# Loading the first unit tile by tile, splitting layer 2's first step, and moving layer 3's sums to ScalarE in a cross-network kernel

## What was changed

There are four parts. For unit 0 the first group is loaded by four transfers of one tile, each with a semaphore of its own, layer 1 is done in four steps of one tile, the later groups are issued as earlier tiles land, and all 16 tiles of layer 2 are made by VectorE. Half of unit 0's stores and the load of the base indices go to ScalarE's queue. Layer 2's first step of four tiles becomes two of two tiles, in every unit, and GpSimd's first tile is contracted before the single-tile step. The sums of layer 3 are made by ScalarE, with 32 activations of 16 elements a partition for each unit that write out their accumulator; the last unit's stay on VectorE.

```diff
+def pool_tiles(layer, u):
+    return () if (layer, u) == (2, 0) else (5, 6, 7)
+def steps_of(layer, u):
+    if layer == 1:
+        return ((0, 1), (1, 1), (2, 1), (3, 1)) if u == 0 else ((0, 4),)
+    if layer == 2:
+        return (0, 2), (2, 2), (4, 4 if u == 0 else 1), (8, 4), (12, 2), (14, 2)
+    return (0, 4), (4, 1), (8, 4), (12, 4)
+def order_of(layer, u):
+    if not pool_tiles(layer, u):
+        return [("step", i) for i in range(len(steps_of(layer, u)))]
+    if layer == 2:
+        return [("step", 0), ("step", 1), ("pool", 0), ("step", 2), ("pool", 1), ("pool", 2),
+                ("step", 3), ("step", 4), ("step", 5)]
+    return [("step", 0), ("step", 1), ("pool", 0), ("pool", 1), ("step", 2), ("pool", 2), ("step", 3)]
...
-            sp.dma_start(base_sb[:, :, :], base).then_inc(ids_in, 16)
...
-            store(0)
+            sp.wait_ge(turned, 1)
+            store(sp, 0, 0)
             load_first(0)
-            for g in range(GROUPS):
-                load(0, g)
+            for t in range(G):
+                load(0, t, 1, tile_in[t])
+            sp.wait_ge(tile_in[1], 16)
+            load_group(0, 1)
+            sp.wait_ge(tile_in[3], 16)
+            load_group(0, 2)
+            sp.wait_ge(*loaded(0, G))
+            load_group(0, 3)
...
-                for i in range(len(STEPS_2)):
+                for i in range(len(steps_of(2, u))):
                     multiply(2, u, i, x1)
-                    if u == 0 and i == 0:
+                    if u == 0 and i == 2:
                         turn(1)
-                    if i == 2:
-                        if u == 0:
-                            sum_d(0, 0)
-                        else:
-                            sum_d(u - 1, 2)
+                if u == 0:
+                    sum_d(0, 0)
...
+            def sum_3(u):
+                act.wait_ge(relu_ready[2], u + 1)
+                kept = relu_out[2][:, :].rearrange("p (e b d) -> p b e d", e=2, d=D // 2)
+                for b in range(S // 2):
+                    last = nc.scalar.activation(kept[:, b, :, :], kept[:, b, :, :], ACT.Copy,
+                                                accum_out=z[:, 2, u * 32 + b:u * 32 + b + 1])
+                last.then_inc(summed[2], 1)
...
+            act.dma_start(base_sb[:, :, :], base).then_inc(ids_in, 16)
...
+            act.wait_ge(turned, 1)
+            store(act, 0, 1)
             base_tile(0)
...
                 after_3(u)
+                if u + 1 < UNITS:
+                    sum_3(u)
```

More of the change, by code:

```diff
@@ L27 @@
 BASE_ROW = M - 1
[L31 to L34, removed]
 POOL_SLOTS = 4
-ORDER_2 = (("step", 0), ("step", 1), ("pool", 0), ("pool", 1), ("step", 2), ("pool", 2), ("step", 3), ("step", 4))
-ORDER_3 = (("step", 0), ("step", 1), ("pool", 0), ("pool", 1), ("step", 2), ("pool", 2), ("step", 3))
 AHEAD = 5
 MIDDLE = 11
-def in_order():
-    yield from ((1, 0, i) for i in range(len(STEPS_1)))
+def pool_tiles(layer, u):
+    return () if (layer, u) == (2, 0) else (5, 6, 7)
@@ L45, in in_order, with stages @@
+def stages():
+    yield 1, 0
     for u in range(UNITS):
-        yield from ((2, u, i) for i in range(len(STEPS_2)))
+        yield 2, u
         if u + 1 < UNITS:
-            yield from ((1, u + 1, i) for i in range(len(STEPS_1)))
-        yield from ((3, u, i) for i in range(len(STEPS_3)))
+            yield 1, u + 1
+        yield 3, u
 def places():
[L55 to L64, removed]
@@ L65, in places @@
-    return out
-PLACES = places()
-def made(layer, u, i=-1):
[L72 to L82, removed]
+    out, owner, at, made, number, pool = {}, [0] * RING, 0, 0, 0, {}
+    for layer, u in stages():
+        for i, (_, count) in enumerate(steps_of(layer, u)):
+            if at + count > RING:
+                at = 0
+            out[layer, u, i] = number, at, max(owner[at:at + count]), made + count
+            for k in range(count):
+                made += 1
+                owner[at + k] = made
+            at += count
+            number += 1
+        if layer > 1:
+            for i in range(len(pool_tiles(layer, u))):
+                pool[layer, u, i] = len(pool)
@@ L85, in build, with used @@
+    return out, pool
+PLACES, POOL_PLACES = places()
+def made(layer, u, i=-1):
+    return PLACES[layer, u, i % len(steps_of(layer, u))][0] + 1
+def used(layer, u):
+    return PLACES[layer, u, len(steps_of(layer, u)) - 1][3]
 def build(nc, ids, base, table, dense_t, w1a, w1b, wsq, w2, w3, wt1, bt1, wt2, bt2, wt3, out):
@@ L156, in build @@
         first_in = sem("first_in")
+        tile_in = [sem(f"tile_in{t}") for t in range(G)]
         spread_in = [sem(f"spread_in{i}") for i in range(BUFFERS)]
@@ L174, in loaded, with store @@
         def loaded(u, t):
+            if u == 0 and t < G:
+                return tile_in[t], 16
             q = GROUPS * u + t // G
-            return spread_in[q % BUFFERS], 16 * (q // BUFFERS + 1)
+            return spread_in[q % BUFFERS], 16 * (q // BUFFERS + (q % BUFFERS > 0))
+        def store(engine, u, f):
+            times = 3 - f
+            for g in range(2):
+                for c in range(2):
+                    to = scratch[u, J * f, g * BLK + c * (BLK // 2)]
+                    to = bass.AP(tensor=to.tensor, offset=to.offset, ap=[[N, J], [M * N, times], [1, BLK // 2]])
+                    at0 = 64 * f + 32 * g + 16 * c
+                    src = xt[u % 2][at0:at0 + J, :].rearrange("p (a n) -> p a n", a=1)
+                    engine.dma_start(to, src.to_broadcast([J, times, BLK // 2])).then_inc(scratch_in[u % 2], 16)
         def to_h1(t, g):
@@ L191, in _ @@
         def _(sp):
[L192 to L203, removed]
             def load_first(u):
@@ L211, in load_first, with load, load_group @@
                 sp.dma_start(first[:, :], src).then_inc(first_in, 16)
-            def load(u, g):
+            def load(u, t, count, landed):
+                src = scratch[u, t, :]
+                src = bass.AP(tensor=src.tensor, offset=src.offset, ap=[[N, RUN], [8 * N, STEP], [N, count], [1, N]])
+                sp.dma_start(tiles(u, t, count), src).then_inc(landed, 16)
+            def load_group(u, g):
                 sp.wait_ge(scratch_in[u % 2], 128 * (u // 2 + 1))
-                src = scratch[u, G * g, :]
-                src = bass.AP(tensor=src.tensor, offset=src.offset, ap=[[N, RUN], [8 * N, STEP], [N, G], [1, N]])
-                sp.dma_start(tiles(u, G * g, G), src).then_inc(loaded(u, G * g)[0], 16)
+                load(u, G * g, G, loaded(u, G * g)[0])
             for f in range(F):
@@ L225, in _ @@
                              ids.rearrange("(u s) (f j) -> f s u j", s=S, f=F)[f, :, 1:UNITS, :]).then_inc(ids_rest_in, 16)
-            store(0)
+            sp.wait_ge(turned, 1)
+            store(sp, 0, 0)
             load_first(0)
-            for g in range(GROUPS):
-                load(0, g)
+            for t in range(G):
[6 more added lines that the diff above has]
+            load_group(0, 3)
             for u in range(UNITS - 1):
-                store(u + 1)
+                sp.wait_ge(turned, u + 2)
+                for f in range(F):
+                    store(sp, u + 1, f)
                 load_first(u + 1)
@@ L235, in _ @@
                     sp.wait_ge(prod_ready, made(3, u - 1, 2))
-                load(u + 1, 0)
+                load_group(u + 1, 0)
                 if u >= 1:
                     sp.wait_ge(prod_ready, made(3, u - 1, 3))
-                load(u + 1, 1)
+                load_group(u + 1, 1)
                 sp.wait_ge(prod_ready, made(3, u, 0))
                 sp.wait_ge(square_ready, u + 1)
-                load(u + 1, 2)
+                load_group(u + 1, 2)
                 sp.wait_ge(prod_ready, made(3, u, 1))
-                sp.wait_ge(pool_ready, pool_step(u, 3, 2) + 1)
-                load(u + 1, 3)
+                sp.wait_ge(pool_ready, POOL_PLACES[3, u, 2] + 1)
+                load_group(u + 1, 3)
             sp.wait_ge(prod_ready, made(3, UNITS - 2))
@@ L273, in products @@
                 x = (x1_pool, x2_pool)[layer - 2]
-                pool.wait_ge(*loaded(u, POOL_TILES[0]))
                 pool.wait_ge(x_pool_ready[layer - 2], u + 1)
-                for i, t in enumerate(POOL_TILES):
-                    k = pool_step(u, layer, i)
+                for i, t in enumerate(pool_tiles(layer, u)):
+                    k = POOL_PLACES[layer, u, i]
+                    pool.wait_ge(*loaded(u, t))
                     if k >= POOL_SLOTS:
@@ L307, in multiply @@
             def multiply(layer, u, i, x):
-                t, count = (STEPS_1, STEPS_2, STEPS_3)[layer - 1][i]
+                t, count = steps_of(layer, u)[i]
                 _, at, free, _ = PLACES[layer, u, i]
@@ L320, in layer_1 @@
                 dve.wait_ge(x0_ready, u + 1)
-                for i in range(len(STEPS_1)):
+                for i in range(len(steps_of(1, u))):
                     multiply(1, u, i, x0)
@@ L352, in _ @@
```

(13 more changed lines are left out.)

## The computation

```python
e = jnp.stack([tbl_0[ids[:, 0]], ...], axis=1)          # 1024 x 32 x 16
x0 = xk = e
for W in (W0, W1, W2):                                  # W: 32 x h x 64, h = 32, 64, 64
    xk = relu(einsum('bmd,bhd,mhk->bkd', x0, xk, W))    # 1024 x 64 x 16
    outs.append(sum(xk, axis=2))
h = concatenate([concatenate(outs, axis=1), dense_ctx], axis=1)
h = maximum(h @ W_top1 + b_top1, 0.0)
h = maximum(h @ W_top2 + b_top2, 0.0)
y = h @ W_top3
```

## The kernel as it stood

| | before |
|---|---|
| median of 3 runs | 693.77 us |
| profiled execution, its own time | 692.29 us |
| its span in the profile | 690.5 us |
| granted clock of TensorE, mean share of full speed | 0.983 |
| TensorE matmul busy | 567.4 us (82%) |
| VectorE busy | 562.1 us (81%) |
| GpSimd busy | 468.6 us (68%) |
| ScalarE busy | 220.9 us (32%) |
| chain of waits | TensorE 55%, VectorE 25%, issue 5%, ScalarE 5%, DMA 5% |

### Its profile

How to read it: one execution, slowest core, us unless ns; L and a number is a source line. 1 busy time by engine, 2 the same in 40 slices (tenths; PEclk the granted TensorE clock), 3 DMA queues, 4 the chain that set the end, 5 groups by cost and what they waited for, 6 DMA issues and landing times.

```text
span 690.5 us, 6460 instructions
## 1 busy us (share of the span) xinstructions
PE 567.4 (82%) x2472; PEld 204.1 (30%) x2472; DVE 562.1 (81%) x227; ACT 220.9 (32%) x351; POOL 468.6 (68%) x356
## 2 busy tenths in 40 slices
PE   0015899898899898989898998899898989895998
PEld 0001223233333233333233332333333333332332
DVE  0026799999998999999999999999999999996400
ACT  0013434334251606060514243241516160603022
POOL 5774696978878787878786969788787873342100
PEclk9998999999999999999999999999999999998999
DMA  4293676777767675858485767767675758480000
GB/s 89 54 394 122 276 272 274 264 280 263 281 226 273 212 292 222 297 194 304 188 301 213 279 265 266 279 258 284 222 293 212 281 216 316 164 252 0 1 0 0
DMA packets 32478, 153.29 MB, mean 222 GB/s; under 512 B 11552, under 2 KB 21536, under 8 KB 24256
## 3 DMA queue, kind: packets, MB, share of 16 engines
q1 hardware_dynamic: 22560, 149.45, 56.7%
q0 software_dynamic: 8192, 2.11, 2.3%
q10 hardware_dynamic: 1696, 1.32, 0.7%
HBM read 147.61 MB, written 5.25 MB: 221 GB/s over the span
## 4 chain that ended last, share of the span: by engine, by line
PE 55%; DVE 25%; issue 5%; ACT 5%; DMA 5%; POOL 2%; SPq 2%; DVEq 0%
PE acc L447 50%; DVE prod L314 23%; ACT x L368 5%; DMA spread<-x_scratch 3%; POOL rows L268 2%; PE x L517 2%; DVE z L326 2%; DMA x_scratch<-xt 1%; SPq L203 1%; PE x L506 1%; PE x L523 1%; PE x L510 0%; DVE xt L304 0%; PE acc L506 0%; DMA rows<-table,idx 0%
## 5 line engine op out<-in xcount | busy, mean ns | idle before, releaser
L314 DVE TENSOR_TENSOR prod<-spread,x 128x4096 f32<-128x4096 f32 (+2 forms) x160 | 527.8, 3344 | 59.6 <-ACT x L368 33.2
L447 PE MATMUL acc<-prod,w 128*64 128x512 f32 x1920 | 446.6, 607 | 117.3 <-DVE prod L314 117.2
L268 POOL DMA_INDIRECT rows<-table,idx x256 | 243.5, 951 | 77.8 <-issue 72.4
L280 POOL TENSOR_TENSOR prod_pool<-spread,x_pool 128x1024 f32<-128x1024 f32 x96 | 224.8, 2373 | 94.3 <-ACT x_pool L368 57.5
L447 PEld LDWEIGHTS acc<-prod,w 128*64 128x64 f32 x1920 | 156.4, 139 | 396.0 <-issue 372.8
L368 ACT ACTIVATE x<-acc 64x512 f32<-64x512 f32 x128 | 73.0, 570 | 80.2 <-PE acc L447 78.2
L447 PE MATMUL acc<-prod_pool,w 128*64 128x512 f32 x384 | 94.9, 592 | 0.0
L375 ACT ACTIVATE relu_out<-acc 128x512 f32<-128x512 f32 x48 | 28.7, 598 | 169.7 <-PE acc L447 169.0
L368 ACT ACTIVATE x_pool<-acc 64x512 f32<-64x512 f32 x128 | 75.8, 592 | 1.9
L381 ACT ACTIVATE x<-first 128x1024 f32<-128x1024 f32 x16 | 16.4, 1028 | 100.2 <-DMA first<-x_scratch 100.2
L447 PEld LDWEIGHTS acc<-prod_pool,w 128*64 128x64 f32 x384 | 32.4, 137 | 50.0 <-issue 49.4
(11 more groups left out here) (18 smaller groups left out, 19.0 us busy)
## 6 DMA issues: line engine op xcount, KB each, us to landing
spread<-x_scratch SPq DMA_DIRECT2D x64, 2048.0 KB, 9.6
first<-x_scratch SPq DMA_DIRECT2D x16, 512.0 KB, 3.7
rows<-table,idx POOLq DMA_INDIRECT x256, 6.1
x_scratch<-xt SPq DMA_DIRECT2D x64, 48.0 KB, 6.7
x_scratch<-xt SPq DMA_DIRECT2D x64, 32.0 KB, 5.6
w<-w ACTq DMA_DIRECT2D x2, 512.0 KB, 4.3
spread<-wt SPq DMA_DIRECT2D x2, 384.0 KB, 5.2
spread<-wt SPq DMA_DIRECT2D x1, 512.0 KB, 5.6
```

Source lines behind the costliest of these rows:

```text
L268: nc.gpsimd.indirect_dma_start(rows[u % 2][:, j * D:(j + 1) * D], None, table, bass.IndirectOffsetOnAxis(ap=idx[:, u, j:j + 1], axis=0)).t ...
L280: nc.gpsimd.tensor_tensor(prod_pool[:, k % POOL_SLOTS, :], tiles(u, t, 1)[:, 0, :], x[:, :], ALU.mult).then_inc(pool_ready, 1)
L314: nc.vector.tensor_tensor(prod[:, at:at + count, :], tiles(u, t, count), x[:, :].rearrange("p (a n) -> p a n", a=1).to_broadcast([P, count ...
L447: last = nc.tensor.matmul(to[K * blk:K * blk + K, :], w, moving[:, blk * BLK:(blk + 1) * BLK], start=start, stop=stop)
```

## Timing with the edit

The edit saved 2.5% of the run time.

The changed kernel took 676.82 us (median of 4 runs, 673.33 to 685.33), the kernel before 693.38 us beside it (4 runs). The ratio is 0.9746, with a 95% interval of 0.9698 to 0.9794; the run of 685.33 us, whose granted clock was lower, is not in the ratio. The gain of the medians is 16.6 us; the two profiled executions (692.29 and 675.90 us) differ by 16.4 us.

The account below looks back on a forecast made before the run. The prediction took VectorE to set the pace in the steady stretch. From 693.8 us it subtracted 12.6 us for 14 units, 1.5 us for the last and 7 us for the start: 672.7 us, stated as 672, between 660 and 686 us.

Parts of the forecast that it names:

- the gain from the split: Layer 2, each unit: TensorE starts some 2.1 us earlier and finishes about 1.2 us earlier; splitting costs VectorE 0.15 us.
- The start: Unit 0: layer 1 ends 10 us earlier; three more VectorE tiles and unit 1's load give part back, leaving 7 us.
- the premise that VectorE sets the pace of a unit: Steady stretch: VectorE bounds each unit of about 36.7 us, idling only 1.71 us while layer 2's result is spread.
- the sums' share: Layer 3's sum, a 0.67 us reduce per unit, leaves VectorE; less 0.15 us for the split, 0.5 us per unit.
- The unit's mean: Steady units shorten by 0.5 us (VectorE's work) to 1.3 us (work and wait); 0.9 us taken, 12.6 us over 14.
- The price on ScalarE: Small activations at 0.45 us each make x0 4.5 us late, units 2.5 us longer, 721 us; slower by over 0.5%: 0.11.
- The end: The last unit, with nothing to overlap, gives about 1.5 us.

## Review

### Why the prediction was right, and where it was off

The forecast was 672 us, between 660 and 686 us; 676.82 us were measured. The direction and the gain from the split were right. The start was sized too large, and the premise that VectorE sets the pace of a unit fell, so that the sums' share was reasoned wrongly.

**The main cause** of the gain is the split of layer 2's first step. Alone it was worth 6.7 us (686.70 us), and it alone shortens the undisturbed unit. A unit turns on x2, layer 2's result, for which VectorE waits before layer 3. In undisturbed units (the load on time, TensorE's granted clock at its full level) TensorE began layer 2 3.03 us after VectorE instead of 4.55 us and ran it through in about the same time (14.05 and 13.95 us), so x2 was ready 19.44 us after VectorE began layer 2 instead of 20.86 us. That 1.4 us is what the shortest unit lost: 36.70 to 35.29 us. The prediction let TensorE begin 2.1 us and end 1.2 us earlier; the runs show 1.5 and 1.4 us. The mechanism held. These are the lines of TensorE in which layer 2 begins, before and after:

```profile
321.81 4.51 PE L447 MATMUL acc<-prod,w 128*64 128x512 f32 x20 [1.36 <-DVE prod L314]
...
346.16 7.09 PE L484 MATMUL acc<-prod,w 128*64 128x512 f32 x32 [0.28 <-DVE prod L341]
```

Before, TensorE waited for layer 2's first product. After, layer 2's first 16 matmuls follow without a gap on 16 of layer 3, at 349.65: the first product was there, and TensorE itself was not free. Its idle time in an undisturbed unit fell from 3.9 to 2.6 us.

**The unit's mean.** The prediction took 0.9 us per unit, between 0.5 us (VectorE's work) and 1.3 us (work and wait), 12.6 us in all. In the profiles the 14 units lost 0.80 us on average, 11.2 us. The range held, but its lower end rested on VectorE's work, which sets nothing here; that 0.9 us came so near 0.80 us was in part luck. What held the mean back is that x2 came late in some units. In the changed kernel six of the units 2 to 14 had x2 20.1 to 20.8 us after VectorE began layer 2, the others after 19.44 us; that makes 5.7 of the 6.6 us by which these units exceed 35.29 us each. Each of the six follows a stretch in which TensorE's granted clock was 1.2 instead of 2.4 GHz and it began layer 2 late. The other 0.9 us is VectorE itself, which had waited for the load of the next unit's first four tiles and came to layer 3 when x2 was ready.

Before the change both cost almost nothing. The granted clock fell three times between 100 and 600 us as well, but x2 was ready after 20.86 or 20.87 us in each of the units 1 to 14: TensorE's idle time took the slow matmuls up, 2.5 us of it being left in such a unit instead of 3.9 us. And behind a late load a wait of up to 1.71 us for x2 followed in any case: seven waits for the load, 5.7 us in all, lengthened one unit by 0.2 us.

The late loads have a part in the low clock, too. With half of that load left out, no wait for it was left, the granted clock stayed at 2.4 GHz from 122 to 600 us, the units from unit 2 on all took 35.3 us, and the kernel 670.45 us. TensorE's idle time ahead of layer 1 was 1.73 us in the units of that run from unit 3 on. In the changed kernel, in units with a late load, it was 2.0 to 3.1 us, and four of the six slow stretches began behind such idle time; the two others had no late load ahead of them. How much the clock costs by itself was not separated, since no run held the loads late and the clock up. Why some loads are late is open, too. They were not late by sharing with the next group's load: issuing that one only after the first had landed gave 681.11 us.

**The sums on ScalarE.** The prediction counted VectorE's sum of layer 3, a reduce of 0.67 us a unit, as work that leaves the path, less an estimated 0.15 us for splitting a step; with the split alone the same nine tiles took 9.93 us instead of 9.87 us, 0.06 us more. Moved alone, the sums gained nothing: 693.52 us and most units at 36.72 us, because VectorE then waits longer for its inputs. With the split in place they matter: with the sums put back into the changed kernel it took 683.74 us, a gain of 9.2 instead of 16.6 us (ratios 0.9842, 0.9797 to 0.9888, and 0.9746, 0.9698 to 0.9794: the intervals just miss each other, so the size is rough). They matter not as work but as slack. With the sum on VectorE, layer 1's product comes 0.6 us later: VectorE's spare time in the shortest unit is 0.22 us instead of 0.81 us, and TensorE's idle time ahead of layer 1 is 2.33 us instead of 1.73 us. Over the units 2 to 14, in one profile each, VectorE was late for x2 by 3.3 us in all with the sum and 0.9 us without, and x2 itself was late by 11.8 and 5.7 us. The three parts alone, start, split and sums, add up to 4.8 + 6.7 - 0.1 = 11.4 us, less than the 16.6 us together.

**The price on ScalarE.** The prediction feared that each of the 32 small activations of a unit takes 0.45 us with its accumulator, which would make x0, ScalarE's copy for the next layer 1, late; it had 0.31 us to spend. An activation of 16 elements took 200 ns and the read of its accumulator 187 ns, but they overlap: a pair every 0.20 us, 6.5 us a unit. x0 was never the late input: in each of the eight waits for the load, the square, which ScalarE makes of the same tiles after the copy of x0, was waiting for the same load. The Trainium skill, "ScalarE: Activation LUTs", section "What ACT_TABLE_LOAD costs", gives 186 ns plus 0.833 ns per element for an activation with immediate scale and bias and says that ACTIVATEs back to back overlap by about 93 ns. The trace agrees on the first, with 200 ns for 16 elements; an activation and the read of its accumulator overlap here by about 0.09 us.

**The start.** The step that failed is the term of 7 us for the start; 3.7 us came of it in the profile. The prediction let layer 1 of unit 0 end 10 us earlier and gave 3 us back. TensorE did end it 8.2 us earlier (46.96 instead of 55.19 us), and layer 2 of unit 0 began 8.2 us earlier. But the next unit's data follow from its transpose on VectorE, which the change also moves from behind four tiles of layer 2 to behind eight: 4.3 us after layer 2's begin before, 8.7 us after it now. 3.8 us were left, and unit 1's first product, which waited 4.92 us for its load, came 3.7 us earlier. With the start alone changed the kernel, in another execution in which its tiles landed sooner, took 688.55 us, 4.8 us less; there the transpose came 6.2 us and that product 5.8 us earlier. Nor did the four groups of unit 0's load land together before the change, as the prediction had it: they landed at 43.7, 48.8, 54.2 and 59.0 us, and VectorE's 17.08 us were a wait for the first alone.

**The end.** 1.5 us were forecast for the last unit; the last interval between VectorE's sums of layer 2 went from 36.21 to 34.79 us, 1.4 us. In the profiles, then, 3.7 + 11.2 + 1.4 us and 0.2 us behind the last of these sums make the 16.5 us between the spans, where the prediction had 7 + 12.6 + 1.5.

### What to carry to other kernels

Where two engines feed each other in turn, look for the value that closes the loop: giving the slower starter its first piece earlier shortened each undisturbed unit by 1.4 us, while taking 0.67 us of work from the engine that waits for that value gained nothing. Slack is worth money once a change has used it up. Before, 3.9 us of idle time in a unit hid slow matmuls and late loads; with 2.6 us left, each slow stretch in the steady units made the next x2 0.7 to 1.3 us late. And the same move that was worth nothing alone was worth some 7 us after the loop had been tightened. When a unit is long, ask of each wait in it whether the next wait would have taken its place: the visible wait for the load was mostly followed by one for x2, or hid it. Last, a faster start is passed on only as far as the next unit's own chain is started earlier; look where in the order that chain begins.

### What the runs showed of the hardware

An activation that writes out its accumulator shows as two records, 200 and 187 ns long, yet the pairs follow each other every 0.20 us: the durations in the rows add up to twice the time that they take.

TensorE's granted clock averaged 0.983 before, 0.967 after, and 0.980 with half of the first group's load left out. With the split its idle time of a unit gathers ahead of layer 1, and in some units the contraction of that layer ran at the lower of its two clock levels, 1.2 instead of 2.4 GHz: the 16 matmuls of layer 1 took 5.35 us after 2.77 us of idle time and 3.65 us after 2.30 us. The length of the idle time alone does not tell the two cases apart. In the changed kernel 5.35 us also followed on 1.98 us of idle time, and 3.65 us on 3.09 us.

In the changed kernel a slow stretch lengthened not the unit in which it fell but the next one. The unit with the 5.35 us took 35.42 us, and the next one, whose x2 came 1.3 us late, 36.59 us. Another unit behind slow matmuls waited 1.73 us instead of 0.81 us for x2 and took 36.22 us. With half of the first group's load left out, and 1.73 us of idle time ahead of layer 1 in each unit from the third on, TensorE ran at the higher level all the way from 122 to 600 us.
